# The last stage of a transformer layer, unrolled with longer lags and one instruction pair for both deviations

## The diff under test

The loop is replaced by straight code of 64 + 7 rounds. Lags grow: transposes 1 to 2, gate product 2 to 3, multiplication by the broadcast row 2 to 4, gated sum 3 to 5, second normalisation 3 to 6, output 4 to 7. The first normalisation moves from its own round to the next. TensorE's list has the transposes ahead of the projection instead of behind it. Both deviations of a round (the first of tile q, the second of tile q - 5) come from one addition and one power, on two columns. Several buffers are deeper, and the broadcast rows of all four batches are loaded at the start.

```diff
-    N = CHUNKS // 2
-    R = 2 * RT
-    TILES = N * R
-    TURN, GATE, NORM, OUT = 1, 2, 3, 4
+    TILES = CHUNKS * RT
+    LONG, SHORT = 8, 4
+    TURN, GATE, GATED, SUM, NORM, OUT = 2, 3, 4, 5, 6, 7
+    ROUNDS = TILES + OUT
...
-        x1 = sb("x1", [P, 4, D])
-        x1_beta = sb("x1_beta", [P, 4, D])
-        x2 = sb("x2", [P, 4, D])
+        x1 = sb("x1", [P, SHORT, D])
+        x1_beta = sb("x1_beta", [P, LONG, D])
+        x2 = sb("x2", [P, LONG, D])
...
-        gated = sb("gated4", [P, 2, D])
-        normed = sb("normed4", [P, 2, D])
-        result = sb("result4", [P, 4, D])
+        gated = sb("gated4", [P, SHORT, D])
+        normed = sb("normed4", [P, SHORT, D])
+        result = sb("result4", [P, SHORT, D])
...
-        mom = sb("mom4", [P, 4, 2, 2])
-        eps_var = sb("eps_var4", [P, 4, 2])
-        rstd = sb("rstd4", [P, 4, 2])
-        minus_half = sb("minus_half4", [P, 1])
+        mom = sb("mom4", [P, LONG, 2, 2])
+        var_eps = sb("var_eps4", [P, 2, 2])
+        rstd = sb("rstd4", [P, LONG, 2])
+        minus_half = sb("minus_half4", [P, 2])
         eps = sb("eps4", [P, 2])
-        bc_in = sb("bc_in4", [P, 2, D])
+        bc_in = sb("bc_in4", [P, B, D])
...
-        def staged(stages):
-
-            def body(i):
-                for r in range(R):
-                    for lag, stage in stages:
-                        if positive(R * i + r - lag + 1):
-                            stage(i + (r - lag) // R, (r - lag) % R)
-            return body
-
-        def rest(stages):
-            for late in range(max(lag for lag, _ in stages)):
-                for lag, stage in stages:
-                    if lag > late:
-                        r = R + late - lag
-                        stage(N - 1 + r // R, r % R)
+        def live(m):
+            return 0 <= m < TILES
...
+            for r in range(ROUNDS + 1):
+                n = r // RT + 1
+                if r % RT == 0 and 2 <= n < CHUNKS:
                     sp.wait_ge(x1_ready, RT * (n - 1))
-                load_chunk(sp, n, par, x, att_scr, attT, x_in, loaded)
-
-            def load_bc(i, r):
-
-                if r % RT or (is_last(i, N) and r == RT):
-                    return
-                load_bc_chunk(i + (r // RT + 1) // 2, (r // RT + 1) % 2)
-
-            def load_bc_chunk(i, par):
-                n = 2 * i + par
-                if positive(RT * (n - 1)):
-                    sp.wait_ge(gated_ready, RT * (n - 1))
-                b = i // 2
-                sp.dma_start(bc_in[:, par], bc_scr[bass.ds(b, 1), :].rearrange("o d -> (o d)").partition_broadcast(P))\
-                    .then_inc(bc_loaded[par], 16)
-
-            def store(i, r):
-                m = R * i + r
-                sp.wait_ge(result_ready, m + 1)
-                sp.dma_start(out_rows[:, bass.ds(m, 1), :].rearrange("p o d -> p (o d)"), result[:, r % 4])\
-                    .then_inc(stored[r % 4], 16)
-
-            load_bc_chunk(0, 0)
-            stages = ((0, load), (OUT, store), (GATE, load_bc))
-            peeled(sp, staged(stages), N)
-            rest(stages)
+                    load_chunk(sp, n, n % 2, x, att_scr, attT, x_in, loaded)
+                if live(r - OUT - 1):
+                    store(r - OUT - 1)
...
+            def invert(q):
+
+                v = q % LONG
+                if live(q):
+                    pool.wait_ge(mom_ready[0], q + 1)
+                if live(q - SUM):
+                    pool.wait_ge(mom_ready[1], q - SUM + 1)
+                pool.tensor_tensor(var_eps[:, q % 2], mom[:, v, :, 1], eps[:, :], ALU.add).then_inc(eps_ready, 1)
+                pool.wait_ge(eps_ready, q + 1)
+                if q >= LONG:
+                    pool.wait_ge(x2_ready, q - LONG + 1)
+                if q - LONG - SUM >= 0:
+                    pool.wait_ge(normed_ready, q - LONG - SUM + 1)
+                pool.tensor_tensor(rstd[:, v], var_eps[:, q % 2], minus_half[:, :], ALU.pow).then_inc(rstd_ready, 1)
+
+            def add_beta(m):
+                pool.wait_ge(x1_ready, m + 1)
+                if m >= LONG:
+                    pool.wait_ge(result_ready, m - LONG + 1)
+                pool.tensor_tensor(x1_beta[:, m % LONG], x1[:, m % SHORT], beta[:, :], ALU.add).then_inc(x1_beta_ready, 1)
+
+            def gate_bc(m):
+                pool.wait_ge(gate_ready, m + 1)
+                if m == 0:
+                    pool.wait_ge(bc_loaded, 16 * B)
+                if m >= SHORT:
+                    pool.wait_ge(normed_ready, m - SHORT + 1)
+                pool.tensor_tensor(gated[:, m % SHORT], gate[:, m % 2], bc_in[:, m // (RT * TC)], ALU.mult)\
+                    .then_inc(gated_ready, 1)
+
+            def scale(m):
+                pool.wait_ge(normed_ready, m + 1)
+                pool.tensor_tensor(normed[:, m % SHORT], normed[:, m % SHORT], gamma[:, :], ALU.mult)\
+                    .then_inc(scaled_ready, 1)
...
-            def invert(w):
-                def stage(i, r):
-                    m, v = R * i + r, r % 4
-                    pool.wait_ge(mom_ready[w], m + 1)
-                    if positive(m - 3):
-
-                        pool.wait_ge((x2_ready, normed_ready)[w], m - 3)
-                    pool.tensor_tensor(eps_var[:, v, w:w + 1], mom[:, v, w, 1:2], eps[:, w:w + 1], ALU.add)\
-                        .then_inc(eps_ready[w], 1)
-                    pool.wait_ge(eps_ready[w], m + 1)
-                    pool.tensor_tensor(rstd[:, v, w:w + 1], eps_var[:, v, w:w + 1], minus_half[:, :], ALU.pow)\
-                        .then_inc(rstd_ready[w], 1)
-                return stage
-
-            def add_beta(i, r):
-                m, v = R * i + r, r % 4
-                pool.wait_ge(x1_ready, m + 1)
-                if positive(m - 3):
-                    pool.wait_ge(result_ready, m - 3)
-                pool.tensor_tensor(x1_beta[:, v], x1[:, v], beta[:, :], ALU.add).then_inc(x1_beta_ready, 1)
-
-            def gate_bc(i, r):
-                m, u = R * i + r, r % 2
-                pool.wait_ge(bc_loaded[r // RT], 16 * (i + 1))
-                pool.wait_ge(gate_ready, m + 1)
-                if positive(m - 1):
-                    pool.wait_ge(normed_ready, m - 1)
-                pool.tensor_tensor(gated[:, u], gate[:, u], bc_in[:, r // RT], ALU.mult).then_inc(gated_ready, 1)
-
-            def scale(i, r):
-                m, u = R * i + r, r % 2
-                pool.wait_ge(normed_ready, m + 1)
-                pool.tensor_tensor(normed[:, u], normed[:, u], gamma[:, :], ALU.mult).then_inc(scaled_ready, 1)
-
-            stages = ((0, invert(0)), (NORM, invert(1)), (TURN, add_beta), (NORM, scale), (GATE, gate_bc))
-            peeled(pool, staged(stages), N)
-            rest(stages)
...
+            for r in range(ROUNDS):
+                if 0 <= r - 1 < TILES + SUM:
+                    invert(r - 1)
+                if live(r - OUT):
+                    scale(r - OUT)
+                if live(r - GATED):
+                    gate_bc(r - GATED)
+                if live(r - 1):
+                    add_beta(r - 1)
...
+            def normalise(m):
+                v = m % LONG
+                dve.wait_ge(rstd_ready, m + 1)
+                nc.vector.tensor_scalar(x2[:, v], x1[:, m % SHORT], mom[:, v, 0, 0:1], rstd[:, v, 0:1],
+                                        ALU.subtract, ALU.mult).then_inc(x2_ready, 1)
+
+            def normalise2(m):
+                v = (m + SUM) % LONG
+                dve.wait_ge(rstd_ready, m + SUM + 1)
+                if m >= SHORT:
+                    dve.wait_ge(result_ready, m - SHORT + 1)
+                nc.vector.tensor_scalar(normed[:, m % SHORT], gated[:, m % SHORT], mom[:, v, 1, 0:1], rstd[:, v, 1:2],
+                                        ALU.subtract, ALU.mult).then_inc(normed_ready, 1)
+
+            def add_up(m):
+                dve.wait_ge(scaled_ready, m + 1)
+                dve.wait_ge(x1_beta_ready, m + 1)
+                if m >= SHORT:
+                    dve.wait_ge(stored[m % SHORT], 16 * (m // SHORT))
+                nc.vector.tensor_tensor(result[:, m % SHORT], normed[:, m % SHORT], x1_beta[:, m % LONG], ALU.add)\
+                    .then_inc(result_ready, 1)
...
-            stages = ((0, first), (TURN, low), (NORM, add_x2), (0, moments(0)), (OUT, add_up), (NORM, moments(1)),
-                      (0, normalise), (NORM, normalise2))
-            peeled(dve, staged(stages), N)
-            rest(stages)
+            for r in range(ROUNDS):
+                if live(r):
+                    first(r)
+                if live(r - SUM):
+                    add_x2(r - SUM)
+                if live(r):
+                    first_stats(r)
+                if live(r - SUM):
+                    second_stats(r - SUM)
+                if live(r - TURN):
+                    low(r - TURN)
+                if live(r):
+                    moments(0, r)
+                if live(r - SUM):
```

(198 more changed lines are left out.)

## The computation

```python
def layer_norm(x, gamma, beta):
    mu = jnp.mean(x, axis=-1, keepdims=True)
    var = jnp.mean(jnp.square(x - mu), axis=-1, keepdims=True)
    return (x - mu) * jax.lax.rsqrt(var + EPS) * gamma + beta
...
x = x + _L0_attn_ref(_layernorm(x, axis=-1), Wq, Wk, Wv, Wo)      # ends with "out @ Wo"
x = x + _L0_ffn_ref(_layernorm(x, axis=-1), ...)
...
# in _L0_ffn_ref, on its own normed input x:
broadcast = (thought @ bc_w + bc_b)[:, None, :]                    # one row for each of the 4 batches
gate = jax.nn.sigmoid(x @ gate_w + gate_b)
out = x + gate * broadcast
return layer_norm(out, out_gamma, out_beta)
```

## The kernel as it stood

| what | value |
|---|---|
| measured time, median of 3 | 3819.21 us (3815.4 to 3819.69) |
| span of the profiled execution | 3820.3 us |
| mean granted TensorE clock | 0.972 |
| last stage: first instruction to the end of the span | 3272.50 to 3820.3 us |
| first and last residual sum (L1513) start at | 3286.10 and 3788.04 us |
| 3700 to 3780 us, busy of 80: TensorE, VectorE, GpSimd | 62.65, 59.54, 58.43 us |

### One profiled run, no edit

The page is one execution under the profiler, slowest core; times in us unless marked ns, Lnnn a source line. Parts: engine busy times, 40 slices in busy tenths (PEclk is TensorE's granted clock), DMA queues, the critical chain, the costliest instruction groups (busy, mean ns, idle before and its releaser), DMA issues. The chain is left out here.

```text
span 3820.3 us, 62157 instructions
## 1 busy us (share of the span) xinstructions
PE 3539.2 (93%) x20716; PEld 2075.5 (54%) x20716; DVE 2430.6 (64%) x4220; ACT 1417.1 (37%) x1873; POOL 1943.8 (51%) x1276
## 2 busy tenths in 40 slices
PE   8999997999999999999999999999999984778876
PEld 6888884444554445454455545545555431466664
DVE  4333335777777677677677766767767733477776
ACT  2222221445444444444444544444444450111111
POOL 0000004466566565565656656556565660377776
PEclk9999997999999999999999999999999997899999
DMA  4554544131322313123122131322313104333442
GB/s 174 190 182 169 187 181 112 46 76 32 78 55 71 74 33 84 43 74 73 46 70 66 52 74 46 79 51 58 73 46 79 35 12 172 107 131 135 139 140 72
DMA packets 213045, 345.31 MB, mean 90 GB/s; under 512 B 19828, under 2 KB 56692, under 8 KB 212264
## 3 DMA queue, kind: packets, MB, share of 16 engines
q1 hardware_dynamic: 212776, 341.76, 30.3%
HBM read 205.37 MB, written 134.23 MB: 89 GB/s over the span
## 5 line engine op out<-in xcount | busy, mean ns | idle before, releaser
L800 DVE TENSOR_REDUCE maxima<-ps_side 128x1 f32<-128x512 f32 (+3 forms) x2560 | 1462.0, 601 | 528.0 <-PE ps_side L985 322.7
L750 POOL TENSOR_TENSOR probs<-probs 128x2048 f32<-128x2048 f32 (+1 forms) x320 | 1181.9, 3694 | 877.7 <-PE ps_top L1031 877.7
L896 ACT ACTIVATE probs<-ps_scores 128x1024 f32<-128x1024 f32 (+3 forms) x1280 | 1097.9, 894 | 1223.8 <-PE ps_scores L964 617.9
L985 PE MATMUL ps_side<-k_stack,q_stack 96*128 96x512 f32 (+3 forms) x2560 | 972.0, 428 | 26.1 <-DMA k_stack<-qk_scr 12.5
L985 PEld LDWEIGHTS ps_side<-k_stack,q_stack 96*128 96x128 f32 x2560 | 464.0, 192 | 693.3 <-DVE maxima L800 524.1
L964 PE MATMUL ps_scores<-q_stack,k_stack 98*128 98x512 f32 (+3 forms) x2560 | 792.0, 400 | 31.4 <-issue 28.6
L1031 PE MATMUL ps_top<-probs,v_in 128*32 128x512 f32 (+3 forms) x5120 | 601.5, 542 | 0.0
L964 PEld LDWEIGHTS ps_scores<-q_stack,k_stack 98*128 98x128 f32 x2560 | 477.5, 196 | 130.1 <-issue 59.7
L1045 PE MATMUL ps_bottom<-probs,ones 128*32 128x512 f32 (+1 forms) x2560 | 314.2, 563 | 1.7 <-POOL probs L750 1.7
L147 POOL TENSOR_TENSOR var_eps<-moments,eps 128x4 f32<-128x4 f32 x16 | 3.2, 201 | 498.7 <-DVE moments L166 498.7
L988 PE MATMUL ps_side<-mask_qk,ident_b 128*128 128x128 bf16 x1024 | 238.6, 234 | 0.0
(11 more groups left out here) (161 smaller groups left out, 4037.8 us busy)
## 6 DMA issues: line engine op xcount, KB each, us to landing
qk_scr<-qk_out SPq DMA_DIRECT2D x128, 512.0 KB, 2.8
q_stack<-qk_scr SPq DMA_DIRECT2D x192, 256.0 KB, 4.2
k_stack<-qk_scr SPq DMA_DIRECT2D x192, 256.0 KB, 6.1
x_in<-in_L_attn_x SPq DMA_DIRECT2D x32, 1024.0 KB, 10.7
att_scr<-att_out SPq DMA_DIRECT2D x64, 512.0 KB, 2.8
attT<-att_scr SPq DMA_DIRECT2D x32, 1024.0 KB, 8.7
v_scr<-v_out SPq DMA_DIRECT2D x64, 256.0 KB, 2.0
v_in<-v_scr SPq DMA_DIRECT2D x16, 1024.0 KB, 10.6
```

The lines of the kernel that those rows point to most:

```text
L750: pool.tensor_tensor(probs[:, one, :, w0:CH], probs[:, one, :, w0:CH], probs[:, other, :, w0:CH], ALU.add).then_inc(pair_summed, 1)
L800: nc.vector.tensor_reduce(maxima[:, u.step % TC, h, tb, sc + 1:sc + 2], ps_side[:, u.bank, 0:width], AX.X, ALU.max).then_inc(side_read, 1)
L896: nc.scalar.activation(probs[:, probs_buffer(ls, j), 2 * pair:2 * pair + 2, w0:CH], ps_scores[:, pair, :, w0:CH], ACT.Exp, scale=SCALE).th ...
L985: last = nc.tensor.matmul(ps_side[:, u.bank, 0:width], q_stack[0:QK_ROWS, c, h, tb * P:(tb + 1) * P], k_stack[0:QK_ROWS, par, h, sc * CH:s ...
```

## On the chip

The kernel needs nearly the same time, 0.46% more.

| kernel | median us | ratio to the kernel before, 95% interval |
|---|---|---|
| before | 3819.45 | 1 |
| after | 3836.39 (3832.22 to 3840.57) | 1.0046 (1.0031 to 1.006) |

The profiled execution of the kernel after has a span of 3830.2 us.

What follows compares the result with a forecast made beforehand. A chain through VectorE and TensorE was taken to bound last-stage rounds at 7.3 us; 0.85 us over about 60 rounds saves 51, less 4 for a longer end, net about 47: 3772 us, range 3748 to 3802.

Steps and rivals of the forecast that it cites:

- the ring: Last stage: first sum through VectorE's normalisation, TensorE's transposes and projection, back to VectorE; forecast at 7.3 us a round.
- VectorE's two waits for rstd: Last stage, before the two normalisations: VectorE's waits of 0.69 and 0.50 us for GpSimd, forecast to go.
- the second normalisation: Last stage, on VectorE: took 1.45 us where the first took 0.55; forecast to shorten, with only small GpSimd operations beside it.
- a wait before the transposes: Last stage: TensorE's wait for the normalised tile, 1.94 us before the change, forecast not to vanish.
- the end of the stage: Time after the last first sum, 32 us before; forecast to grow by 4 us with output seven rounds behind, not four.
- TensorE's own 6.2: TensorE's work per round of the last stage: transposes 0.41, gate product 3.07, projection about 2.7 us.
- today's 8.15: Length of a last-stage round in the kernel before the change, in us; forecast to fall by some 0.85.
- The five VectorE steps: Last stage, on VectorE: first sum, add, two statistics and the low part, forecast at 0.61 us each.
- The forecast's own other side: Both normalisations collide with GpSimd's large operations, taking 1.45 us; rounds 8.2 us, kernel 3825 us; slower given 0.08.
- the forecast's 60 rounds: Last stage: about 60 rounds, each some 0.85 us shorter, forecast to save 51 us.

## Looking back

### Why the prediction was wrong

**The main cause.** The change puts TensorE's transposes ahead of the projection, and that closes a ring: the first residual sum, the gated sum, two statistics, the low part and the first normalisation on VectorE, then the transposes of that tile, the projection of a later tile, and that tile's residual sum. With the projection put first again, and all else of the change kept, the chain spans two rounds, every round takes 6.15 us, TensorE is busy the whole time and the kernel takes 3691.7 us: the order costs the changed kernel 145 us, and without it the change would have been 3.3% faster instead of 0.5% slower. Inside the ring a second cause made it longer than it had to be, 8.55 us on average where a round took 8.16 before: the gated sum on VectorE starts 0.08 us after GpSimd's addition of beta has begun and takes 1.76 us instead of 0.68. With that addition taken off GpSimd the ring takes 7.23 us in each round and the kernel 3759 us.

**What was right.** The forecast saw the ring and its size: 7.3 us were summed up, and 7.23 us is what it takes undisturbed. Its terms were each within 0.11 us, and the two largest errors cancel: from the first sum to the first normalisation 3.25 us were forecast and 3.14 measured, from the transposes to the next first sum 3.41 and 3.52. It also was right that VectorE's two waits for rstd, GpSimd's 1/sqrt(var + eps), go, that the second normalisation falls from 1.45 to 0.54 us, that TensorE keeps a wait before the transposes, and that the end of the stage costs little (32.3 us behind the last first sum, then 33.9; 4 us more were forecast).

**The step that failed.** The ring was taken at its undisturbed length in all rounds: "That is 7.3 us, between TensorE's own 6.2 and today's 8.15." The five VectorE steps, the gated sum among them, were each given 0.61 us, from the start of a statistics step to the start of the next step. That step took 0.69 to 0.70 us in all 64 rounds of the kernel before, 60 of them beside a large operation of GpSimd, so it could not show what such an operation does to the gated sum. GpSimd's place in the new round was weighed for the two normalisations only. It runs one addition and one power, then three operations of 1.3 us, and the last, the addition of beta, ends 5.8 us after the moments (mean and variance) that start the chain (3705.45 + 0.23 = 3705.68 to 3710.18 + 1.30 = 3711.48 in one round). The moments are done 3.2 us into a round, so that addition ends 1.8 us into the next one if it takes 7.23 us, and the gated sum, second in VectorE's new list, starts 0.61 us into it. In the kernel before, the gated sum waited for GpSimd's product and so always ran when GpSimd had stopped (0.68 or 0.69 us in all 64 rounds). The collision adds 1.07 us to the ring: 8.30 us, already longer than the 8.16 of the rounds before. With TensorE kept busy by four spare matmuls, at full clock, each of the last 55 rounds takes exactly that, and the kernel 3824.7 us.

The forecast's own other side was near: a ring of 8.2 us and 3825 us by a collision with GpSimd. It had the right engine and the wrong operation. The normalisations, which it feared for, take 0.51 and 0.54 us in the steady rounds.

**What it lacked.** In a round with the collision TensorE stops 1.94 us instead of 0.85 before the transposes, and in 24 of the 32 such rounds among the last 55 the granted clock then shows its lower level, 1.2 GHz: the four transposes take up to 1.11 us instead of 0.66, and the first matmuls of the projection follow at the lower pace. Such a round takes 9.90 us, 1.6 more than 8.30. The delay also moves the next gated sum past GpSimd's operation (the addition of beta ends at 3711.48, the sum starts at 3711.89), so the round behind it takes 7.23 us. The two nearly cancel: the mean of 9.90 and 7.23 is 8.57, against 8.30 in each round with the clock held up. The fall of the clock is thus worth about 12 us here on balance (3836.4 against 3824.7 with the spare matmuls), and the collision, with the fall of the clock that hangs on it, 77 (3836.4 against 3759.1 without the addition of beta on GpSimd).

**How the sum comes out.** Over the last 55 rounds, (23 x 7.23 + 8 x 8.30 + 24 x 9.90) / 55 = 8.55 us, where 7.3 were forecast and 8.16 were there before. From the first to the last first sum the stage takes 522 us instead of 502; the stage's start, some 6 us sooner, and its end, 1.6 us longer, bring that to about 15, near the 17 us measured. Of the 64 us between forecast and measurement (3772 and 3836.4) the rounds alone make 75 (8.55 less 7.3 over the forecast's 60 rounds); the start, which the forecast left out, and the end give some 9 back.

**How the collision reads.** The first sum reads PSUM and SBUF and takes 0.67 to 0.69 us in all 64 rounds of the changed kernel, also when it starts in the middle of a GpSimd product; the gated sum, which reads two SBUF tiles, takes up to 1.77. The Trainium skill, SBUF — State Buffer, section "Who interferes with whom", says that a VectorE instruction with two SBUF inputs contends with a GpSimd instruction that reads SBUF, and that one with at most one such input (outside the two-port modes) does not. The trace agrees, with 1.76 against 0.68 us for the one and 0.69 for the other.

**What stays open.** One pair of instructions for both deviations was not tried alone. In the steady rounds of the changed kernel its power takes 1.49 us beside VectorE's second normalisation and output sum, and about 0.7 when the stage starts; two separate pairs took 0.72 + 0.55 + 0.19 + 0.83 = 2.29 us in a round before. How much earlier GpSimd's list would end with the power undisturbed, and whether that alone would clear the gated sum, no run here shows.

### What to carry to other kernels

When steps get longer lags, draw the ring that each in-order engine's list closes: a step that waits for another engine, set ahead of a step that this other engine waits for, chains the two engines, here in spite of the larger lags. Put the work whose inputs are long ready first; here that order alone was worth 145 us. When a step takes its place in a new round, look at what the other engines do at that moment, not only at what it waits for: the collision here shows as a longer instruction (1.76 us instead of 0.68, no idle time before it). It cost time only while the instruction stood in the ring: with the projection first it still happened, and every round took TensorE's own 6.15 us.

### What was not expected of the hardware

- Stops of up to 1.94 us in rounds of 8.2 us left TensorE's clock almost full in the kernel before (0.95 from 3400 to 3600 us, 1.00 from 3600 to 3780), while in the kernel after stops of 1.94 and 0.85 us took it to the lower level in 24 of 55 rounds (0.90 to 0.92 in the same stretches). Four more matmuls in each round, which left a stop of 1.04 us, kept it at 1.00. Why the kernel before kept its clock with nearly the same stops, no run here shows.
- The collision lengthens whichever of the two starts later. In the kernel with the projection first, 58 of the 60 operations of GpSimd that started while VectorE's gated sum was running took 1.74 to 1.84 us instead of 1.29 (1.76 us from 3606.22, with the gated sum running from 3605.87 to 3606.81). The 58 that were running when a gated sum began kept 1.28 to 1.31 us; there the sum ended about 0.55 us after them, or kept its 0.68 us where 0.12 us of them or less were left.
